# Attention pairs of one half of the heads run among the projection of the other half, in a kernel of cross-attention, scan mixer and experts

### What is the reference?

```python
# B = 16 batches, SQ = 64 queries, SKV = 1601 context tokens, D = 512, 16 heads of 32
q = (xq @ Wq.T).reshape(B, SQ, NUM_HEADS, HEAD_DIM)
kv = (xkv @ Wkv.T).reshape(B, SKV, 2, NUM_HEADS, HEAD_DIM)
k, v = (kv[:, :, 0], kv[:, :, 1])
att = jax.nn.softmax(jnp.einsum('bxhd,byhd->bhxy', q, k) * scale, axis=-1)
x = jnp.einsum('bhxy,byhd->bxhd', att, v).reshape(B, SQ, H)
return x @ Wout.T + bout
...
x = x + _L0_xattn_ref(_layernorm(x, axis=-1), ctx_1024, ...)
x = x + _L0_attn_ref(_layernorm(x, axis=-1), ...)   # scan mixer
x = x + _L0_ffn_ref(_layernorm(x, axis=-1), ...)    # experts
```

### What does the change do?

Each batch is worked in two steps, one for each half of the heads; a step has four periods. A period projects the keys and the values of one chunk (three tiles, the last chunk four) for the step's half, and runs one whole pair of the half projected in the step before. Turns, keys and values go round three PSUM banks; a pair's scores and turned probabilities share the four banks of `s_ps`. A pair is no longer spread over three turns: scores stand at the start of its period and mixing at its end. The values have 256 columns a matmul and the keys 384 or 450. Chunk 0 is turned twice per batch, since ten tiles of turned context are held for thirteen. The context comes in single tiles of 128 tokens through three places, and its loads are issued ahead of a batch's stores. GpSimd forms the queries pair by pair. The output weights get their own buffer and are loaded at the start of the mixer.

```diff
-CH0 = [0, 256, 512, 768, 1024, 1280]
-CHN = [256, 256, 256, 256, 256, SKV - 1280]
...
+CHUNKS = [[0, 1, 2], [3, 4, 5], [6, 7, 8], [9, 10, 11, 12]]
 RING = 3
...
-PE_STEPS = [("turn", 0, 0), ("mix", -1, 1), ("mix", -1, 2), ("scores", 1, 1), ("turn", 0, 1), ("scores", 1, 0), ("scores", 1, 2),
-            ("scores", 1, 3), ("turn", 0, 2), ("mix", -1, 3), ("turn", 0, 3), ("mix", 0, 0)]
-ACT_STEPS = [("high", -1, 2), ("products", -2, 0), ("exp", 0, 0), ("exp", 0, 1), ("high", 0, 0), ("high", -1, 3), ("exp", 0, 2),
-             ("exp", 0, 3), ("high", 0, 1)]
-DVE_STEPS = [("max", 1, 1), ("max", 1, 0), ("max", 1, 2), ("max", 1, 3), ("low", 0, 1), ("low", 0, 2), ("low", 1, 0), ("low", 0, 3)]
-
-PE_NEXT = [("turn", 3), ("mix", 3)]
-ACT_NEXT = [("high", 3), ("high", 3)]
-DVE_NEXT = [("low", 3), ("low", 3)]
-TURNS = range(-1, PAIRS + 2)
-S_ORDER = [k for what, _, k in PE_STEPS if what == "scores"]
+BANKS = 3
...
+PERIODS = len(CHUNKS)
+STEPS = 2 * B + 1
+ALL_PAIRS = B * PAIRS
+CT_TILES = 10
+FIRST = len(CHUNKS[0])
+
+PE_STEPS = [("scores", 0), ("turn", 0), ("keys", 0), ("probs", 0), ("turn", 1), ("keys", 1), ("probs", 1), ("probs", 2), ("turn", 2),
+            ("values", 0), ("probs", 3), ("turn", 3), ("values", 1), ("mix", 0)]
+ACT_STEPS = [("products", 0), ("turn", 0), ("exp", 0), ("exp", 1), ("exp", 2), ("exp", 3), ("keys", 0), ("high", 0), ("turn", 1),
+             ("keys", 1), ("high", 1), ("high", 2), ("turn", 2), ("values", 0), ("high", 3), ("turn", 3), ("values", 1)]
+DVE_STEPS = [("max", 1), ("max", 0), ("max", 2), ("max", 3), ("turn", 0), ("keys", 0), ("low", 0), ("turn", 1), ("keys", 1),
+             ("low", 1), ("low", 2), ("turn", 2), ("values", 0), ("low", 3), ("turn", 3), ("values", 1)]
+S_ORDER = [1, 0, 2, 3]
+
+
+def chunk_of(s, i):
+
+    return i if s % 2 == 0 else (i + 1) % PERIODS
+
+
+def place_of(s, i):
+
+    return [6 if s % 2 == 0 else 0, 0, 3, 6][chunk_of(s, i)]
+
+
+def turned_chunk(s, i):
+
+    if s >= 2 * B:
+        return None
+    if s % 2 == 0:
+        return (s, i + 1) if i < PERIODS - 1 else None
+    return {1: (s, PERIODS - 1), 3: (s + 1, 0) if s + 1 < 2 * B else None}.get(i)
...
+    def load(self, sp, b, i):
+        place, n = self.loads % RING, TOKENS[i]
+        self.loads += 1
+        sp.dma_start(self.ring[place][0:n, :], self.context[b, i * P:i * P + n, :]).then_inc(self.ctx_in[place], 16)
...
+            def load(n):
+
+                if n >= RING:
+                    sp.wait_ge(filled, before("turn", n - RING) + 1)
+                places.load(sp, *TURNED[n])
+
...
-            for b in range(B - 1):
-                for c in range(RING, NCH):
-                    sp.wait_ge(t_done, b * NTILE + TILES_TO[c - RING])
-                    places.load(sp, b, c)
-                for c in range(RING):
-                    sp.wait_ge(t_done, b * NTILE + TILES_TO[c + RING])
-                    places.load(sp, b + 1, c)
-                store(b)
-            for c in range(RING, NCH):
-                sp.wait_ge(t_done, (B - 1) * NTILE + TILES_TO[c - RING])
-                places.load(sp, B - 1, c)
-            sp.wait_ge(t_done, (B - 1) * NTILE + TILES_TO[RING + 1])
-            sp.dma_start(places.wout, Wout.rearrange("(c p) d -> p c d", p=P)).then_inc(places.wout_in, 16)
+                    sp.dma_start(inv_dram[b:b + 1, h, :, :, :].rearrange("a u x k -> x (a u) k"),
+                                 inv[h * SQ:(h + 1) * SQ, :].rearrange("x (u k) -> x u k", u=2)).then_inc(o_out, 16)
+
+            n = RING
+            for s in range(STEPS):
+                for i in range(PERIODS):
+                    for _ in turned_in(s, i):
+                        if n < len(TURNED):
+                            load(n)
+                            n += 1
+                    if s >= 3 and s % 2 and i == 1:
+                        store((s - 3) // 2)
             store(B - 1)
...
+            def queries(gp):
+
+                n, k, at = gp // PERIODS, gp % PERIODS, gp % 2
+                if gp >= 2:
+                    pool.wait_ge(o_done, gp - 1)
+                pool.wait_ge(q_in[n % 2], 64 * (n // 2) + 64)
+                if gp >= 2:
+                    pool.wait_ge(s_done, (gp - 1) * SBANKS)
...
+            load_q(0)
+            load_q(1)
+            queries(0)
+            for gp in range(ALL_PAIRS):
+                if gp + 1 < ALL_PAIRS:
+                    queries(gp + 1)
+                if gp % PERIODS == 0 and gp and gp // PERIODS + 1 < 2 * B:
+                    load_q(gp // PERIODS + 1)
+                p = gp % PAIRS
+                pool.wait_ge(qb_done, 8 * min(gp + 2, ALL_PAIRS))
+                pool.wait_ge(av_read, gp + 1)
+                if p == 0 and gp:
+                    pool.wait_ge(o_out, 96 * (gp // PAIRS))
+                pool.tensor_tensor(o[:, p % 2, p // 2, :], av[:, gp % 2, 0, :], av[:, gp % 2, 1, :], ALU.add).then_inc(o_done, 1)
+            pool.wait_ge(o_out, 96 * B)
+            pool.wait_ge(qb_done, 8 * ALL_PAIRS)
...
+            def bank_of(n):
+
+                if n >= BANKS:
+                    pe.wait_ge(low_done, n - BANKS + 1)
+                return proj[n % BANKS]
+
...
+            def keys(s, i, k):
+
+                c, at = chunk_of(s, i), place_of(s, i)
+                out = bank_of(before("keys", s, i, k))
+                pe.wait_ge(low_done, before("turn", last_turned(s, i)) + 1)
+                g = 2 * (s % 2) + k
+                for d in range(DC):
+                    w, m = (slice(None), d, slice(g * P, (g + 1) * P)), (slice(None), d, slice(at * P, at * P + width(c)))
+                    mm = split3(out[:, 0:width(c)], wkv_hi[w], wkv_lo[w], cT_hi[m], cT_lo[m], d == 0, d == DC - 1)
+                mm.then_inc(filled, 1)
+
+            def values(s, i, k):
+
+                c, at = chunk_of(s, i), place_of(s, i)
+                out = bank_of(before("values", s, i, k))
+                for x, t in enumerate(CHUNKS[c][2 * k:2 * k + 2]):
+                    n, col = TOKENS[t], (at + 2 * k + x) * P
                     for d in range(DC):
+                        w, m = (slice(None), d, slice(col, col + n)), (slice(None), d, slice(D + 256 * (s % 2), D + 256 * (s % 2) + 256))
+                        mm = split3(out[0:n, 256 * x:256 * x + 256], cT_hi[w], cT_lo[w], wkv_hi[m], wkv_lo[m], d == 0, d == DC - 1)
+                mm.then_inc(filled, 1)
...
+            def scores(gp):
+
+                p = gp % PAIRS
+                pe.wait_ge(qb_done, 8 * gp + 8)
+                if p % PERIODS == 0:
+                    pe.wait_ge(low_done, before("keys", gp // PERIODS, PERIODS - 1, 1) + 1)
+                for j in S_ORDER:
+                    if gp:
+                        pe.wait_ge(e_lo_done, (gp - 1) * NQ + j + 1)
+                    n = SBN[j] + SBN[j] % 2
+                    k = k2[:, p, S_AT[j]:S_AT[j] + n]
+                    pe.matmul(s_ps[:, j, 0:n], qb_hi[:, gp % 2, :], k, start=True, stop=False)
+                    pe.matmul(s_ps[:, j, 0:n], qb_lo[:, gp % 2, :], k, start=False, stop=True).then_inc(s_done, 1)
+
+            def turn_probs(gp, u):
+
+                pe.wait_ge(exp_done, gp * SBANKS + u + 1)
                 for k, i in enumerate(QUADS[u]):
+                    n = TOKENS[i]
+                    mm = pe.transpose(s_ps[0:n, u, k * P:(k + 1) * P], e[:, i * P:i * P + n], ident[:, :])
+                mm.then_inc(et_done, 1)
+
+            def mix(gp):
+
+                p = gp % PAIRS
+                if gp:
+                    pe.wait_ge(av_read, gp)
+                if p % PERIODS == 0:
+                    pe.wait_ge(low_done, before("values", gp // PERIODS, PERIODS - 1, 1) + 1)
+                for u in range(NQ):
+                    pe.wait_ge(e_lo_done, gp * NQ + u + 1)
+                    for i in QUADS[u]:
+                        n = TOKENS[i]
+                        mm = pe.matmul(av_ps[:, 0:256], v2[0:n, i, 2 * p:2 * p + 2, :, :].rearrange("t h s d -> t (h s d)"),
+                                       e2[0:n, i, :, :, :].rearrange("t h s x -> t (h s x)"),
+                                       start=(i == QUADS[0][0]), stop=(i == QUADS[-1][-1]))
+                mm.then_inc(av_done, 1)
+
+            pe.wait_ge(zeroed, 4)
+            for n in range(FIRST):
+                turn(n)
+            for s in range(STEPS):
+                for i in range(PERIODS):
+                    turns, gp = list(turned_in(s, i)), PERIODS * (s - 1) + i
+                    for what, k in PE_STEPS:
+                        if what == "turn" and k < len(turns):
+                            turn(turns[k])
+                        elif what == "keys" and s < 2 * B:
+                            keys(s, i, k)
+                        elif what == "values" and s < 2 * B:
+                            values(s, i, k)
+                        elif what == "scores" and gp >= 0:
+                            scores(gp)
+                        elif what == "probs" and gp >= 0:
```

(249 more changed lines are left out.)

285 lines of the change are left out of this document (60 added, 225 removed).

### What did one profiled run look like?

One profiled execution on the slowest core, in us unless ns is written; L12 is line 12 of the kernel. 1 busy time (PEld: TensorE's weight loads), 2 busy tenths in 40 slices (PEclk: granted clock), 3 DMA queues, 4 the chain that ended last, 5 costly groups with the idle time before them and its releaser, 6 DMA issues. The chain is left out here.

```text
span 2533.4 us, 37106 instructions
## 1 busy us (share of the span) xinstructions
PE 2313.5 (91%) x15164; PEld 2078.0 (82%) x15164; DVE 1279.1 (50%) x2319; ACT 1153.9 (46%) x2822; POOL 354.1 (14%) x457
## 2 busy tenths in 40 slices
PE   7999999999999999999999999999999774599995
PEld 6989888888888888888888889898989643399995
DVE  5464646465656555565656464646464647500002
ACT  2363736464646455555546464636363621011110
POOL 2002020101111020202020202020202047200001
PEclk9999999999999999999999999999999977699998
DMA  5102011110102020101020202020202061177773
GB/s 198 41 7 55 8 54 21 42 36 26 37 25 38 24 45 17 45 17 47 15 53 9 53 9 53 9 60 2 61 1 53 5 186 43 64 254 245 250 251 116
DMA packets 105593, 163.21 MB, mean 64 GB/s; under 512 B 24640, under 2 KB 35392, under 8 KB 105296
## 3 DMA queue, kind: packets, MB, share of 16 engines
q1 hardware_dynamic: 101328, 149.82, 19.6%
q0 software_dynamic: 4096, 11.02, 1.6%
HBM read 145.02 MB, written 15.79 MB: 63 GB/s over the span
## 5 line engine op out<-in xcount | busy, mean ns | idle before, releaser
L625 DVE TENSOR_TENSOR k<-s_ps,k 64x512 fp32r<-64x512 f32 (+1 forms) x384 | 273.3, 712 | 372.6 <-ACT k L551 366.5
L416 PE MATMUL s_ps<-cT_hi,wkv_hi 128*128 128x256 f32 (+1 forms) x1536 | 448.2, 292 | 10.0 <-DVE cT_lo L620 10.0
L417 PE MATMUL s_ps<-cT_lo,wkv_hi 128*128 128x256 f32 (+1 forms) x1536 | 441.0, 287 | 0.0
L418 PE MATMUL s_ps<-cT_hi,wkv_lo 128*128 128x256 f32 (+1 forms) x1536 | 440.2, 287 | 0.0
L551 ACT ACTIVATE k<-s_ps 64x512 fp32r<-64x512 f32 (+1 forms) x384 | 235.0, 612 | 408.3 <-PE s_ps L418 403.6
L416 PE MATMUL ve_ps<-wkv_hi,cT_hi 128*128 128x512 f32 (+1 forms) x832 | 336.2, 404 | 0.0
L417 PE MATMUL ve_ps<-wkv_lo,cT_hi 128*128 128x512 f32 (+1 forms) x832 | 327.8, 394 | 0.0
L418 PE MATMUL ve_ps<-wkv_hi,cT_lo 128*128 128x512 f32 (+1 forms) x832 | 327.3, 393 | 0.0
L556 ACT ACTIVATE e<-s_ps,neg_max 128x406 f32<-128x406 f32 (+1 forms) x512 | 299.7, 595 | 48.4 <-DVE neg_max L632 46.0
L652 DVE TENSOR_TENSOR v<-ve_ps,v 128x512 fp32r<-128x512 f32 (+1 forms) x208 | 143.8, 691 | 335.9 <-ACT v L588 335.9
L467 PE MATMUL av_ps<-e,v 128*128 128x256 f32 (+1 forms) x1664 | 283.0, 298 | 29.9 <-ACT q L568 29.9
(11 more groups left out here) (190 smaller groups left out, 3519.1 us busy)
## 6 DMA issues: line engine op xcount, KB each, us to landing
w<-in_L_ffn_W_dram SPq DMA_DIRECT2D x64, 1024.0 KB, 7.5
ring<-in_ctx_dram SPq DMA_DIRECT2D x96, 512.0 KB, 8.0
q<-q_dram POOLq DMA_DIRECT2D x64, 64.0 KB, 5.7
o_dram<-o SPq DMA_DIRECT2D x64, 64.0 KB
ob<-o_dram SPq DMA_DIRECT2D x16, 256.0 KB, 3.2
disp<-zeros SPq DMA_DIRECT2D x1, 2560.0 KB, 16.7
xin<-disp SPq DMA_DIRECT2D x8, 320.0 KB, 7.0
eout<-y POOLq DMA_DIRECT2D x8, 320.0 KB, 3.1
```

The lines of the kernel that those rows point to most:

```text
L416: pe.matmul(out, w_hi, m_hi, start=first, stop=False)
L417: pe.matmul(out, w_hi, m_lo, start=False, stop=False)
L418: return pe.matmul(out, w_lo, m_hi, start=False, stop=last)
L625: dve.tensor_tensor(k_at(c, half, sub, 1), k_view(c, half, sub), k_at(c, half, sub, 0).bitcast(F32), ALU.subtract).then_inc(k_lo_done, 1)
```

### What were the times without the change?

| | before |
|---|---|
| time, median of 3 | 2535.92 us (2533.11 to 2538.22) |
| profiled execution | 2535.11 us, span 2533.4 us |
| TensorE busy | 2313.5 us (91%) |
| VectorE busy | 1279.1 us (50%) |
| ScalarE busy | 1153.9 us (46%) |
| GpSimd busy | 354.1 us (14%) |
| granted TensorE clock, mean | 0.974 |

### Faster or slower?

Faster: a run takes 3.4% less time than it did.

| | before | after |
|---|---|---|
| time, median | 2535.04 us (2533.11 to 2538.22, 4 runs) | 2449.09 us (2447.70 to 2449.53, 4 runs) |
| span of the profiled execution | 2533.4 us | 2447.8 us |
| TensorE busy | 2313.5 us (91%) | 2298.5 us (94%) |
| VectorE, ScalarE busy | 50%, 46% | 54%, 49% |
| last denominators summed at | 2015.2 us | 1930.8 us |

The ratio after to before is 0.9659, with a 95% interval of 0.9642 to 0.9676: 86 us faster. 84.4 us of it lie in the attention stage, 1.2 us behind it.

A forecast was written before the change was run, and what follows sets the result against it. TensorE was taken to bound attention: 113 us per batch plus bank waits gave 118.5 against 122.2, saving 59 us over 16 batches; +11 (end) and +5 (weights) left -43, 2493 us. Forecast 2490, 8 in 10 within 2435 to 2535.

The forecast's parts named there:

- TensorE bounds the stage and the gain lies in the pairs: Attention stage: TensorE's waiting inside the pairs goes; pairs need 35 us per batch where 46 are spent.
- TensorE's work hardly changes: Attention projection, per batch: keys 35.8 us before, 35.0 after; values 36 before, 37 after; extra turns about 1.1 us.
- The step that failed: Projection banks: TensorE waits about 1 us in each of five turning periods of eight, giving 118.5 us per batch.
- the bare sum of 113: TensorE's work per batch in attention: keys 35, values 37, turns 6 and pairs 35 us, before bank waits.
- the strongest way to the other side: Projection banks emptied later: each turning period loses 3.5 us, not 1; 200 us, time about 2690 us; slower 0.11.
- The unfilled end: Last four attention pairs, without work beside them or overlap: 8 us each where 5.4 before, +11 us.
- The start of the mixer: Output weights are now loaded at the mixer's start, an estimated +5 us.

### Why the direction was foretold, and only half of the gain

**The main cause** of the 86 us is that TensorE no longer waits inside the attention pairs. Before, a pair's scores, maximum, exponential, split and mixing could be laid only over the neighbouring pair, and a pair took 5.4 us of TensorE's time for some 4.3 us of work. By the distance of matmul starts, waits for other engines took 8.7 us of each batch (the larger rows of the profile's list, which counts from modelled ends, hold 73 us in the pairs over all 16 batches). After, the keys and values of the other half of the heads stand between the steps, the listed waits are 9 us, nearly all in the last four pairs, and a batch takes 116.2 us for 122.2: the pairs take 10.4 us less and the keys 0.5, values and turns 5.0 more. With exactly the same tiles and loads but each pair run by itself behind its projection, the kernel took 3054 us; with only the values moved behind the pair, 2848 us. What fills the pair decides.

**That TensorE bounds the stage and the gain lies in the pairs:** right. The prediction put the pairs' own work at 35 us per batch for 46 spent; by the starts they took 44.8 us before and now take 34.4 us. The Trainium skill, "Perfetto Trace Analysis", section "Optimization Strategy", says that where a kernel has regimes with different most-contended engines, interleaving them may help. This case is near to that but not the same: TensorE was the busiest engine in both regimes, for 75.55 of 77 us in the projection and 42.00 of 46 in the pairs, where ScalarE (35.42) and VectorE (33.59) came close and it waited for them. Interleaving helped here too: TensorE is now busy for 115.69 of 116.24 us.

**That TensorE's work hardly changes:** nearly right. Keys took 35.9 us (35.0 foretold), values 38.6 (37), turns with their waits 7.3 (6). The second turning of chunk 0 costs 26 us in all, by the kernel that leaves it out (foretold 1.1 us a batch, 18 us; measured 1.6 us a batch).

**The step that failed** is the size of the waits for the projection banks: "in the five periods of eight that turn context I expect TensorE to wait about 1 us for a bank: 118.5 us per batch". That was 5.5 us over the bare sum of 113 (five waits of 1 us are 5; no reason is given for the other 0.5). Measured is 116.24, 3.2 us over the sum, of which only 1.8 us are waits for a bank, the gap of 0.35 us between a turned tile and the first values in each of the five periods. The other 1.4 us are terms of the sum: keys and values took 0.9 and 1.6 us more than foretold, turns without their waits and the pairs 0.5 and 0.6 less. Over 16 batches the step makes 16 x (118.5 - 116.2) = 36 of the 43 us by which the foretold gain (43 us) fell short of the measured one (86 us). The timeline of the kernel after shows how little was missing for more waits. TensorE first, the turned tile and the first values:

```profile
1005.31 0.60 PE L451 MATMUL proj<-ident,ring 128*128 128x128 f32 x4
1006.02 0.39 PE L456 MATMUL proj<-wkv_hi,cT_hi 128*128 128x256 f32 x1
```

and VectorE, which empties the banks of the first keys and of the turned tile before:

```profile
1003.93 1.12 DVE L648 TENSOR_TENSOR k<-proj,k 64x384 fp32r<-64x384 f32 x2 [2.68 <-ACT k L587]
...
1005.29 0.68 DVE L643 TENSOR_TENSOR cT_lo<-proj,cT_hi 128x512 fp32r<-128x512 f32 x1
```

The tile turned at 1005.31 needs the bank whose last subtraction ends at 1003.93 + 1.12 = 1005.05: free 0.3 us early, so nothing is waited for. The first values need the one that ends at 1005.29 + 0.68 = 1005.97 and start at 1006.02, 0.35 us later than by the usual distance of starts. So a turning period waits at one place, for a third of the microsecond that was foretold.

**That the strongest way to the other side is the banks, emptied too late:** the mechanism is real, the margin held. With two banks for three TensorE waits 2.6 us before the second keys and 0.9 us before the first values of a turning period, and the kernel takes 2839 us.

**The unfilled end:** the last four pairs take (1925.8 - 1899.5) / 3 = 8.8 us each, 8 were foretold: some 13 us in place of 11. A small part of it is the clock, which fell for two short stretches there (grant 0.90):

```profile
1896.85:1930.80 33.95, 24.37 (x133) 19.91 (x132) 17.36 (x36) 18.49 (x56) 8.77 (x28) 0.90 0.00 0
```

**The start of the mixer:** 5 us more were foretold for loading the output weights there; the time from the last denominators to the end fell by 1.2 us. The load is waited for (13.1 us), but the stage behind attention starts sooner. The kernel before stores its inverse denominators 4 bytes at a time, and the mixer's first loads were issued at 2030.9 us, 11 us after the last of those stores and 15.7 us after the last denominators. The kernel after writes 16 bytes at a time, and its first load, of the output weights, is issued at 1938.98, 4 us after the last store and 8.2 us after the last denominators. First GpSimd's wait for such a store in one batch of the kernel before (1043 to 1165 us), then TensorE's wait for the output weights in the kernel after:

```profile
POOL q L342 <- DMA inv_dram<-inv_den: 12.5, 1, 12.5
```

```profile
PE tp L920 <- DMA wout<-in_L_xattn_Wout_dram: 13.1, 1, 13.1
```

That the wider packets pay for the load is read from the traces; it was not tried by itself.

**The order of loads and stores** is no part of the gain: with a batch's stores issued ahead of the context loads, the kernel took 2450.2 us for 2449.1.

### What carries over to other kernels?

Where one stage keeps the bounding engine dense and the next makes it wait for others, it pays to run them together with the dense work set between the steps of the waiting work, even if matmuls get narrower and some work is done twice: here 10.9 us a batch came back for 5.0 paid. The size of such a gain is found by listing, for each buffer that changes hands, when its last reader is done in the order of that reader's list, and when the next writer comes to it; here the margins were 0.3 us either way, and a guess of one microsecond for each wait made up most of the error. Then try one buffer less: it tells how much of the plan hangs on it.

### What did the runs show of the hardware beyond that?

The granted clock of TensorE was 1.00 through the attention stage of the kernel before, where the longest listed wait between the first and the last denominators was 0.8 us, and in the kernel after up to its last four pairs (0.90 there, with waits of 1.9 us). It was 0.97 with the values behind the pair, 0.96 with two banks and 0.93 with the pair alone, where TensorE waited for 1.5 to 2.9 us in most periods of 17 to 19 us; it fell from 2.4 to 1.2 GHz for stretches of a few microseconds and rose again. So a schedule that leaves a wait of that size in most periods costs more than the waits: with the pair alone the lower clock took 155 of the 568 us lost between the first and the last denominators, with two banks 72 of 348, and with the values behind the pair 53 of 378. The Trainium skill, "TensorE: Matmul & The Clock Gate", Part 1, has the clock at half rate when the engine is idle. The traces agree in the level (grant 0.50 in the stretches where it fell), and here the idle times were waits inside a period, none over 2.9 us with the pair alone.
